# Expert rows gathered through two staging halves, and weight pieces loaded two at a time

### What does this kernel compute?

```python
H = x @ W.T + s * ((x @ A[idx].T) @ Bm[idx].T)         # adapter per batch element
scores = softmax(H @ gate_w.T);  w6, e6 = top_k(scores, 6), normalised
C = 2 * ceil(N * 6 / 64)                               # 64 experts, N = 4096 tokens, D = 512, F = 352
buf[e, pos] = H[token]                                 # rows of each expert, at most C = 768
g, u = buf @ w_gate[e].T, buf @ w_up[e].T
eo = (silu(g) * u) @ w_down[e].T
y[token] += eo[e, pos] * w6
out = x + y + shared_swiglu(H)
```

### What does the change do?

The gather goes into one of two halves of a new tile `xs`, and ScalarE copies the half into `xg` once the transposes before have ended; the gather of tile t waits for the copy of tile t-2. The weights of an expert are issued so that at most two of its four pieces are under way. In `down`, the wait for `xgl` stands ahead of the last matmul of the third block in place of its first. The core of the diff:

```diff
         def load_expert(sp, e, par, parts=range(NLD)):
 
             for n in parts:
                 a = par * WROW + n * LD
-                sp.dma_start(w_raw[:, a:a + LD], wE[e, :, n * LD:(n + 1) * LD]).then_inc(w_loaded[par], 16)
+                sp.dma_start(w_raw[:, a:a + LD], wE[e, :, n * LD:(n + 1) * LD]).then_inc(w_loaded[par][n % 2], 16)
+
+        def wait_weights(eng, par, n):
+
+            for h in range(2):
+                eng.wait_ge(w_loaded[par][h], n * (16 * NLD // 2))
...
+            xs = sb(ctx, "xs", [P, 2 * D])
...
-                            load_expert(sp, 2 * i + par, par)
+                            for n in range(NLD):
+                                if n >= 2:
+
+                                    sp.wait_ge(w_loaded[par][n % 2], (2 * i + 1) * 16)
+                                    hold(sp, "sp")
+                                load_expert(sp, 2 * i + par, par, [n])
                     for par in range(2):
-                        sp.wait_ge(w_loaded[par], 16 * NLD * (E // 2))
-
-                    sp.sem_inc(w_loaded[0], 16 * NLD)
+                        wait_weights(sp, par, E // 2)
+
+                    for h in range(2):
+                        sp.sem_inc(w_loaded[0][h], 16 * NLD // 2)
...
-                    def pick(t, par):
+                    def gather(t, par, fresh=False):
                         col = field(pool, t, T_COL, 0, NCOL * NCOL - 1) & (NCOL - 1)
+                        if not fresh:
+
+                            pool.wait_ge(xg_ready, t - 2)
                         pool.tensor_copy(idxc[par][:], idxT[:, bass.ds(col, 1)]).then_inc(idx_ready, 1)
-
-                    def gather(t, par):
-
                         pool.wait_ge(idx_ready, t + 1)
-                        pool.wait_ge(tx_done, t)
                         hold(pool, "pool")
-                        pool.indirect_dma_start(out=xg[:], out_offset=None, in_=H_d,
+                        pool.indirect_dma_start(out=xs[:, par * D:(par + 1) * D], out_offset=None, in_=H_d,
                                                 in_offset=bass.IndirectOffsetOnAxis(ap=idxc[par][:], axis=0)
-                                                ).then_inc(xg_loaded, 16)
-                        pick(t + 1, 1 - par)
+                                                ).then_inc(xs_loaded[par], 16)
 
...
-                    pick(1, 1)
-                    for t in range(1, 3):
-                        gather(t, t % 2)
+
+                    pool.wait_ge(xg_loaded, 16)
+                    for t in range(1, 4):
+                        gather(t, t % 2, t < 3)
 
                     pool.wait_ge(y_stored, 16 * (TOK // P))
                     with pool.Fori(0, pairs) as i:
                         for par in range(2):
-                            gather(2 * i + par + 3, 1 - par)
+                            gather(2 * i + par + 4, par)
                             add_rows(i, par)
                     for par in range(2):
                         add_rows(pairs, par)
                     for par in range(2):
                         pool.wait_ge(added[par], (pairs + 2) * 16)
+                        pool.wait_ge(xs_loaded[par], (pairs + 1 + par) * 16)
...
 
+                    def rows(t):
+
+                        act.wait_ge(xs_loaded[1], ((t + 1) >> 1) * 16)
+                        if not (isinstance(t, int) and t == 1):
+                            act.wait_ge(xs_loaded[0], (t >> 1) * 16)
+                        act.copy(xg[:], xs[:, bass.ds((t & 1) * D, D)]).then_inc(xg_ready, 1)
+
                     rows_hi(0)
+                    rows(1)
 
                     def split_weights(g, word, fresh):
 
                         qb = act.snap(word & 1023)
                         e = act.snap(qb >> (NCH.bit_length() - 1))
-                        act.wait_ge(w_loaded[0], ((e + 2) >> 1) * (16 * NLD))
-                        act.wait_ge(w_loaded[1], ((e + 1) >> 1) * (16 * NLD))
+                        wait_weights(act, 0, (e + 2) >> 1)
+                        wait_weights(act, 1, (e + 1) >> 1)
...
                             rows_hi(g + 1)
+                            rows(g + 2)
...
 
-                    def wait_turned(g):
-
-                        pe.wait_ge(hm_ready, g + 1)
-                        pe.wait_ge(xgl_ready, g + 2)
-
-                    def down(g, par, after):
+                    def down(g, par, last_tile=False):
                         for n, (f0, fw) in enumerate(FC):
-                            if n == 2:
-                                after()
                             o = par * WROW + DN0 + n * D
-                            last = split_mm(o_ps[:], hh[0:fw, f0:f0 + P], hl[0:fw, f0:f0 + P],
-                                            wh[0:fw, o:o + D], wl[0:fw, o:o + D], n == 0, n == len(FC) - 1)
+                            if n == 2 and not last_tile:
+
+                                pe.wait_ge(hm_ready, g + 2)
+                            nc.tensor.matmul(o_ps[:], hh[0:fw, f0:f0 + P], wh[0:fw, o:o + D], start=n == 0, stop=False)
+                            nc.tensor.matmul(o_ps[:], hh[0:fw, f0:f0 + P], wl[0:fw, o:o + D], start=False, stop=False)
+                            if n == 2 and not last_tile:
+
+                                pe.wait_ge(xgl_ready, g + 3)
+                            last = nc.tensor.matmul(o_ps[:], hl[0:fw, f0:f0 + P], wh[0:fw, o:o + D], start=False,
+                                                    stop=n == len(FC) - 1)
                         last.then_inc(d_done, 1)
 
                     def gate_up(g, par, first):
@@ -1064,7 +1088,7 @@
                             if k == 2 and not first:
                                 pe.wait_ge(hl_ready, g)
                             if k == 3:
-                                pe.wait_ge(xg_loaded, (g + 2) * 16)
+                                pe.wait_ge(xg_ready, g + 1)
...
                         transpose_rows(g0 + 1)
                         if first:
-                            wait_turned(g0)
+                            pe.wait_ge(hm_ready, g0 + 1)
+                            pe.wait_ge(xgl_ready, g0 + 2)
                         else:
-                            down(g0 - 1, 1 - par, lambda: wait_turned(g0))
+                            down(g0 - 1, 1 - par)
                         transpose_h(g0)
                         with pe.If(end > g0 + 1):
                             with pe.Fori(g0 + 1, end) as g:
                                 gate_up(g, par, False)
                                 transpose_rows(g + 1)
-                                down(g - 1, par, lambda: wait_turned(g))
+                                down(g - 1, par)
                                 transpose_h(g)
                         return end
 
@@ -1105,7 +1130,7 @@
                         expert(2 * i + 1, 1, expert(2 * i, 0, g0))
                     last = last_tile(pe)
                     pe.wait_ge(hl_ready, last + 1)
-                    down(last, 1, lambda: None)
+                    down(last, 1, True)
```

More of the change, by code:

```diff
@@ L91, in moe_kernel @@
         idxc = [sb(top, f"idxc{p}", [P, 1], i32) for p in range(2)]
-        w_loaded = [sem(f"w_loaded{p}") for p in range(2)]
+        w_loaded = [[sem(f"w_loaded{p}_{h}") for h in range(2)] for p in range(2)]
         wh_ready, wl_ready = sem("wh_ready"), sem("wl_ready")
@@ L95, in moe_kernel @@
         idx_ready, xg_loaded = sem("idx_ready"), sem("xg_loaded")
+        xs_loaded = [sem(f"xs_loaded{p}") for p in range(2)]
         def load_expert(sp, e, par, parts=range(NLD)):
@@ L488, in group @@
                         if last:
-                            act.wait_ge(w_loaded[0], 16 * NLD)
+                            wait_weights(act, 0, 1)
                             for q in range(NCH):
@@ L855, in moe_kernel @@
             eo = sb(ctx, "eo", [P, 2 * D])
+            xs = sb(ctx, "xs", [P, 2 * D])
             g_ps, u_ps, xt_ps, ht_ps, o_ps = (ps(ctx, n) for n in ("g_ps", "u_ps", "xt_ps", "ht_ps", "o_ps"))
-            tx_done = sem("tx_done")
+            tx_done, xg_ready = sem("tx_done"), sem("xg_ready")
             xgh_ready, xgl_ready, gu_done, silu_done = sem("xgh_ready"), sem("xgl_ready"), sem("gu_done"), sem("silu_done")
```

### Where does the old version spend its time?

The page is one execution under the profiler, slowest core; times in us unless marked ns, Lnnn a source line. Parts: engine busy times, 40 slices in busy tenths (PEclk is TensorE's granted clock), DMA queues, the critical chain, the costliest instruction groups (busy, mean ns, idle before and its releaser), DMA issues.

```text
span 2414.2 us, 49421 instructions
## 1 busy us (share of the span) xinstructions
PE 2213.6 (92%) x11667; PEld 1870.8 (77%) x11668; DVE 1219.0 (50%) x2321; ACT 812.2 (34%) x1701; POOL 967.9 (40%) x1151
## 2 busy tenths in 40 slices
PE   6999999999899999989998999899989989989897
PEld 5887777777688877777877887778777777777786
DVE  6787433223454555545555455455555554545454
ACT  3343121112233333333333333333333333333332
POOL 5777740000234444434434443344434433434334
PEclk8999999999899999999999999999999999999998
DMA  6343112212555555555555455555565565555543
GB/s 231 117 131 123 54 53 74 82 52 81 177 137 142 140 143 143 145 165 140 143 150 164 109 143 157 158 139 141 142 172 143 150 168 138 141 137 140 169 102 69
DMA packets 122550, 320.00 MB, mean 133 GB/s; under 512 B 20513, under 2 KB 29473, under 8 KB 121314
## 3 DMA queue, kind: packets, MB, share of 16 engines
q0 software_dynamic: 57568, 122.92, 25.6%
q1 hardware_dynamic: 64962, 196.82, 22.7%
HBM read 234.54 MB, written 85.66 MB: 133 GB/s over the span
## 4 chain that ended last, share of the span: by engine, by line
PE 52%; DMA 18%; issue 3%; POOLq 1%; POOL 0%; DVE 0%; ACT 0%; DVEq 0%
DMA xg<-H_rows,idxc 18%; PE o_ps L105 6%; PE g_ps L105 6%; PE o_ps L106 5%; PE o_ps L107 5%; PE u_ps L106 5%; PE g_ps L106 5%; PE g_ps L107 5%; PE u_ps L105 5%; PE u_ps L107 5%; PE xt_ps L1045 4%; PE ht_ps L1076 2%; POOLq L863 1%; DMA out_dram<-eo,idxd 0%; POOL out_dram L921 0%
## 5 line engine op out<-in xcount | busy, mean ns | idle before, releaser
L921 POOL DMA_INDIRECT out_dram<-eo,idxd x224 | 409.6, 1829 | 472.1 <-DVE eo L1000 394.7
L105 PE MATMUL g_ps<-wh,xgh 128*128 128x352 f32 x892 | 325.2, 365 | 137.5 <-DMA xg<-H_rows,idxc 128.5
L904 POOL DMA_INDIRECT xg<-H_rows,idxc x224 | 223.5, 998 | 493.9 <-PE xt_ps L1045 246.9
L1000 DVE TENSOR_SCALAR eo<-o_ps,wT 128x512 f32 (+1 forms) x223 | 167.4, 751 | 411.3 <-DMA out_dram<-eo,idxd 212.0
L1006 DVE TENSOR_TENSOR wl<-w_raw,wh x512 | 366.1, 725 | 3.8 <-ACT wh L961 3.7
L1011 DVE TENSOR_TENSOR hm<-gs,u_ps 128x352 f32<-128x352 f32 x223 | 116.2, 521 | 436.1 <-ACT gs L965 436.1
L105 PE MATMUL o_ps<-wh,hh 128*128 128x512 f32 (+1 forms) x669 | 308.4, 461 | 20.0 <-DVE hl L1023 1.7
L961 ACT CAST wh<-w_raw x512 | 302.7, 644 | 37.4 <-issue 30.3
L105 PEld LDWEIGHTS g_ps<-wh,xgh 128*128 128x128 f32 x892 | 168.9, 189 | 176.3 <-DMA xg<-H_rows,idxc 146.7
L965 ACT ACTIVATE gs<-g_ps 128x352 f32<-128x352 f32 x223 | 103.6, 465 | 585.3 <-PE u_ps L107 585.3
L107 PE MATMUL u_ps<-wh,xgl 128*128 128x352 f32 x892 | 291.0, 326 | 0.0
(11 more groups left out here) (204 smaller groups left out, 3801.4 us busy)
## 6 DMA issues: line engine op xcount, KB each, us to landing
w_raw<-wE_dram SPq DMA_DIRECT2D x256, 544.0 KB, 6.5
xraw<-xT_dram SPq DMA_DIRECT2D x16, 512.0 KB
H_rows<-H_s SPq DMA_DIRECT2D x16, 512.0 KB
H_cols<-HT_s SPq DMA_DIRECT2D x16, 512.0 KB
wt_raw<-H_cols SPq DMA_DIRECT2D x8, 1024.0 KB
xraw<-xn_dram SPq DMA_DIRECT2D x32, 256.0 KB, 2.7
out_dram<-xraw SPq DMA_DIRECT2D x32, 256.0 KB
xg<-H_rows,idxc POOLq DMA_INDIRECT x225, 3.4
```

Of the source, the lines that this page charges most:

```text
L105: nc.tensor.matmul(out_, lh, rh, start=first, stop=False)
L904: pool.indirect_dma_start(out=xg[:], out_offset=None, in_=H_d, in_offset=bass.IndirectOffsetOnAxis(ap=idxc[par][:], axis=0)).then_inc(xg_l ...
L921: pool.indirect_dma_start(out=out, out_offset=bass.IndirectOffsetOnAxis(ap=idxd[par][:], axis=0), in_=eo[:, par * D:(par + 1) * D], in_off ...
L1000: dve.tensor_scalar(eo[:, bass.ds((g & 1) * D, D)], o_ps[:], wT[:, bass.ds(col, 1)], None, ALU.mult).then_inc(eo_ready, 1)
```

### What were the times without the change?

| | |
|---|---|
| time, median of 3 runs | 2413.12 us (2409.83 to 2414.72) |
| time of the profiled execution | 2416.37 us |
| its span | 2414.2 us |
| PE (TensorE matmul) busy | 2213.6 us, 92% |
| VectorE, ScalarE, GpSimd busy | 50%, 34%, 40% |
| granted TensorE clock | 0.973 |
| chain that ended last | PE 52%, DMA 18% (all of it `xg<-H_rows,idxc`), issue 3% |

### What did the forecast say?

The prediction took TensorE to bound the part that changes. From 2413 us it subtracted 128 us of waits for rows and 20 us for the moved wait, giving 2265 us, in 2222 to 2292.

### Faster or slower?

The edit saved 7.1% of the run time.

| | before | after |
|---|---|---|
| time, median of 4 runs | 2411.47 us (2400.22 to 2414.72) | 2241.27 us (2233.16 to 2241.89) |
| ratio | | 0.9294, 95% interval 0.9257 to 0.9331 |
| span of the profiled execution | 2414.2 us | 2239.7 us |
| first to last silu, one each of the 223 tiles | 1761.5 us | 1589.8 us |
| granted TensorE clock | 0.973 | 0.99 |

The kernel is 170 us faster; the prediction was 2265 us, in 2222 to 2292. Nearly all of the difference lies in the expert tiles (171.7 us of the 174.5 us by which the spans differ).

The account below looks back on a forecast made before the run.

Parts of the forecast that it names:

- the stops would vanish: TensorE's 62 waits for gathered rows, 128.5 us, go because staging starts the gather over a tile ahead; saves 125 to 130 us.
- The moved wait: In down(), waiting for xgl two matmuls later can save 0.25 us a tile, 55 us in all; counted as 20 us.
- the first possibility: On VectorE, its own issuing makes the gap from xgl to eo, so hl is late and takes the 0.25 us back.
- The limit of two pieces: Two weight pieces under way load an expert more slowly, but the loader's 1534.9 us wait for free room gives slack.
- The ScalarE copy: An added copy of some 0.7 us a tile falls into ScalarE's 2.2 us idle ahead of hh and costs nothing.
- The slower way to the end: ScalarE's copy and waits, or slower weight loads, hold each tile over 0.6 us: 2420 us or more; slower has chance 0.03.

### Why the gain was right in size and its parts were not

**The main cause.** The gain of 170 us comes from taking the gather of the rows off TensorE's path. With the staging halves as the only edit the kernel took 2242.1 us against 2415.7 us before on the same chip, the same as the whole change (2241.3 us). Before, 62 of 223 tiles stopped with nothing to multiply: the only buffer `xg` let the gather start just 4.7 to 5.3 us ahead of the stop, and around it, within some 6 us, three or four weight pieces of an expert had been issued, so that a gather, which landed in 3.4 us in the median, took up to 8.9 us. In the 162 tiles without such pieces no matmul waited for rows. The profile shows 128.5 us of such waits of matmuls. That the stops would vanish, and for 125 to 130 us, was predicted, and the trace after has none of them.

**What the sum left out: the half clock.** The prediction took for the stops only the time in which TensorE stood. In 17 stretches after such stops, 68.3 us, the clock was granted at 1.2 in place of 2.4 GHz; the matmuls ahead of each had stood still for 1.8 to 3.7 us, and matmuls 0.16 us apart came 0.29 us apart. The other stops, up to 3.1 us long, were followed by none. At 0.45 of the time lost the stretches cost up to 31 us, an estimate. With staging alone and with the whole change no such stretch began from the first silu on; with two pieces under way as the only edit, and stops of 55.9 us, one did. In each of the eight kernels profiled, every stretch that touches the tiles follows a stop of TensorE, for the rows in all but one, where it was for `xgl`. So the stops caused them, as far as these runs can show it. 128.5 and 31 us leave some 13 us of the 172.8 us by which staging alone shortened the tiles. The median tile, 7.04 against 7.11 us, is worth about 15 us over 222 tiles by an estimate, which would cover it; 7 us of that is a shorter wait of the weight load ahead of the third `down` block (96.2 against 103.4 us).

The Trainium skill, page "TensorE: Matmul & The Clock Gate", section "HAM oscillation — how this bites in real kernels", describes waits for a DMA between blocks of matmuls that bring the clock down, at a cost of half of the throttled time. By that rule it would be 34 us here, an estimate from 68.3 us; the trace agrees, with 17 stretches after waits for a DMA and matmuls 0.29 us apart for 0.16.

**The moved wait: 20 us predicted, nothing gained.** Moving TensorE's wait for `xgl` two matmuls back in `down` was to save 0.25 us a tile at most. The prediction named both possibilities: VectorE's own issuing between `xgl` and `eo` takes the 0.25 us back, or `eo` follows the end of `down`; and it counted a quarter to a half. That term failed. With the wait put back alone the kernel took 2232.1 us, not above the 2241.3 us of the whole change; with four pieces at once the moved wait was worth 6 us (2242.1 to 2235.7 us). The reason is the first possibility, and it was tested: with one of VectorE's two register loads between `xgl` and `eo` taken ahead of its wait for silu, the kernel took 2185.0 us and the stops of `gate_up` for `hl` (29.3 us of matmuls, 73.1 us of weight loads) were gone. A register load fetches one word of a table in on-chip memory into an engine's register. Register loads aren't drawn in the profile's rows, but the trace has them:

```
between xgl and eo, two register loads of VectorE, sum    tiles   mean period
kernel after, under 650 ns                                 29      6.94 us
kernel after, 650 to 1050 ns                              128      7.08 us
kernel after, 1050 to 1200 ns                              16      7.35 us
kernel after, over 1200 ns                                 48      7.46 us
```

Part of the spread of the periods is the first tiles of experts, with TensorE's own loads; without them the four means are 6.79, 6.98, 7.35 and 7.46 us.

In the kernel after, one such load of VectorE took 0.30 us, and never over 0.33 us, where no other engine's load was under way; where two others' were, the mean was 0.64 us and the longest 1.13 us. In the tile with `eo` 2.16 us after `xgl` VectorE's first load took 0.999 us beside loads of 0.600 us on ScalarE and 0.761 us on GpSimd; in the next tile, 0.316 beside 0.461 and 0.296 us. Their mean on VectorE is 0.367 us before, 0.368 and 0.392 us in the two other kernels without staging, and 0.42 to 0.46 us in the five with it. But staging is only half of it. The two loads took over 1.2 us together in 48 and 35 tiles of the two kernels with staging, the moved wait and both loads in their old place; in 4 and 9 tiles with staging and the old wait; and in at most 2 without staging. That fits the other half of the finding: without staging the moved wait is worth some 41 us (2324.5 to 2283.5 us), with staging little or nothing. Why staging and the moved wait together bring VectorE's loads under those of ScalarE and GpSimd wasn't separated.

**The limit of two pieces.** The prediction gave at most two weight pieces under way neither cost nor gain, and this was right for the whole change: with four pieces at once the changed kernel took 2235.7 us. With staging and the old wait the limit gained 10 us (2242.1 to 2232.1 us). It was read too narrowly as a risk, though. As the only edit to the kernel before, the limit took the time from 2418.9 to 2324.5 us and the waits for rows from 128.5 to 55.9 us. Staging and the limit are two cures of one stop, and their gains don't add: 174 us and 94 us by themselves, 184 us together with the old wait (2415.7 to 2232.1 us).

**The ScalarE copy.** It was predicted to be free, 0.7 us into 2.2 us of idle time. It took 0.62 us, and ScalarE still waited 1.33 us of each tile for TensorE (297.5 us in all), so it is free on ScalarE itself. The slower way to the end, with each tile held back by more than 0.6 us and 2420 us or more, didn't happen. Its sum is loose: 0.6 us over 223 tiles is 134 us, which gives 2420 us only where the moved wait saves nothing, and 2399 us on top of the forecast.

**The sum.** The forecast was 128 us (right) plus 20 us (nothing), against 170 us measured. What was missing is mainly the clock, up to 31 us, and some 0.07 us of each tile. That the total came within 24 us is in part luck: the term that gave nothing hid nearly half of what had been left out.

### What carries over to other kernels?

Where one buffer is both the target of a gather and TensorE's operand, give the gather a buffer of its own and a whole tile of lead; less bulk traffic ahead of it cures part of the same stop, so price such cures together, not one by one. A stop of TensorE can cost more than its length, as 17 of some 60 here did: look at the granted clock after them. Before a wait is moved on one engine, follow the loop through the others, and count the register loads and waits an engine issues between two operations; taken ahead of a wait, one such load was worth 56 us here.

### What did the runs show of the hardware that was not expected?

In the kernel after, a register load from on-chip memory took from 0.30 to 1.13 us on VectorE, and all of the 95 over 0.6 us ran while another engine's load was under way. And in the kernel before, a gather of 256 KB landed a median of 3.4 us after its issue, but 8.9 us where three pieces of 544 KB had been issued in the 1.2 us ahead of it and a fourth 0.4 us behind it.
